# Shared expert of three of eight batches: its products moved from step zero to step six, its down product and sum to the tail

## The chip, the cores and the metric

The kernel runs on one core of a Trainium2 chip. Its engines are TensorE (PE in the profile, its weight loads PEld), VectorE (DVE), ScalarE (ACT), GpSimd (POOL) and SyncE (SP), which here only issues DMAs. They run side by side and wait for one another by semaphores. The metric is the time of one execution on the device in microseconds (us); lower is better.

## The reference

Eight batches of 256 rows with 128 features go through one layer. What is computed, cut to what matters:

```python
xn = layernorm(x)
# attention branch, 16 heads of 64, causal
q, k, v = project(layernorm(xn) * gamma_in)
attn = softmax(mask(q @ k.T))
out = attn @ v
adj = clip(attn + eye, 0, 1); deg = adj.sum(-1)
feats = v
for l in range(2):                       # "layer1", "layer2"
    feats = gelu(adj @ (feats @ gnn_w[l] + gnn_b[l]) / deg + feats)
out = out + feats @ lin_w + lin_b
attention = layernorm(out @ Wo) * gamma_out
# feed-forward branch
shared = (silu(xn @ Ws1) * (xn @ Ws3)) @ Ws2      # gate, up, down
routed = the two best of 8 experts for each row, weighed
x = x + attention + (shared + routed) / 3
```

The shared expert has 256 hidden features. It is the small part that the change moves.

## The kernel before, in words

The order of the work is written out by hand, engine by engine. The work is a sequence of eight batches of five kinds: `first`, `second`, `third`, four times `mid`, and `last`. The routed experts run as 39 blocks of 128 sorted rows. 7 of them lie in `third`, 8 in each `mid`. `first`, `second` and `last` have none: `first` normalises all rows and chooses the experts, `second` counts and sorts (GpSimd scatters the rows to HBM with 32 indirect DMAs), `last` gathers the results back (32 indirect DMAs) and combines them.

A batch has eight steps `s`, one for each pair of heads, and then a tail. Step `s` of a batch does, for different pairs: scores on TensorE (`scores`), mask and maximum on VectorE (`mask_scores`, ends in `negmax`), exponentials on ScalarE (`exps`, one call for each head), the diagonal on VectorE (`set_diagonal`, L1039), turning on TensorE (`turn`), copy on ScalarE (`copy_et`), and the product with the values and the first layer (`layer1`). `copy_vh` and `copy_qk` on ScalarE and `split_qk` on VectorE empty the projections.

In step six VectorE also scales and sums the first half of layer one (`scale_layer1`, L1060 and L1062), for which a gelu waits on ScalarE in step seven. The tail has the second half of it, layer two in two halves (`layer2`, `weigh2`, `scale_weigh2` L1263, `sum_layer2` L1270), two more bias sums (`bias_v` L1070, `bias_f1` L1078), and the output product (`stack`, `out`). GpSimd weighs the values in two halves (`weigh_values`, L691, L693, L696, 128x1024 each); it may start the first half when `norm_values(0)` of step five is done, but in `second` and `last` its own indirect DMAs stand ahead of it.

The shared expert of a batch is: on TensorE 12 matmuls for gate and up (L1470 to L1472 with `w_gate` and `w_up`), on ScalarE one tanh (L773), on VectorE two products (`hidden`, L1198 and L1202, which read PSUM), on TensorE the down product (L1572), on VectorE its sum with x (`add_down`, L1226) and a small memset that tells SyncE that `x_in` may be overwritten (`x_taken`).

The PSUM banks go round by the position of a product in the list of jobs modulo eight, so a job that moves also changes which earlier product each later one follows in its bank (`free_bank`).

Of the kernel before, what the change touches and what calls it, by code (L numbers as in the profile page):

```python
# [39 lines left out]
PAIRS = H // 2  # L40
# [13 lines left out]
EARLY = 8  # L54
KINDS = ("first", "second", "third", "mid", "last")
RUN = {"third": (IN_THIRD, 1), "mid": (PER_MID, 0)}
It = namedtuple("It", "kind r")

def block_at(kind, stage, s):  # L60

    many, lag = RUN.get(kind, (0, 0))
    n = s - stage - lag
    return [n] if 0 <= n < many else []

def product_jobs(kind):

    jobs = []
# [5 lines left out]
    for s in range(PAIRS):  # L75
# [12 lines left out]
        jobs += bturn(s)  # L88
        if s == 0:
            jobs += [("gate_up", 0), ("up", 0)]  # L90
# [3 lines left out]
        if s == 1 and not first:  # L94
            jobs.append(("out_turn", 0))
        if s == 2:
            jobs.append(("down", 0))
# [11 lines left out]
    jobs += two("turn", PAIRS - 1)  # L109
    jobs += bturn(8) + bup(8) + two("layer1", PAIRS - 1) + bdown(8)  # L110
    jobs += two("layer2", 0) + bup(9) + two("weigh2", 0) + bdown(9) + two("layer2", 1)
    if more:
# [101 lines left out]
def build(nc, x, gamma_in, Wq, Wk, Wv, gnn_w, gnn_b, lin_w, lin_b, Wo, gamma_out,  # L214
# [6 lines left out]
    with ExitStack() as ctx:  # L221
# [179 lines left out]
        def _(sp):  # L401
# [26 lines left out]
            def next_x(b, n):  # L428
                need(sp, b, "x_taken", 1)
                sp.dma_start(x_in[:], x_dram[n]).then_inc(once["x_loaded"], 16)  # L430
# [43 lines left out]

            next_x(It("first", None), 1)
            sp.wait_ge(once["o_w_split"], 2)
            place(wo_staged, slice(0, DH), slice(0, PAIRS), "o_w_placed")
            for n in range(2):
                need(sp, It("first", None), "lin_split", n + 1)
                place(lin_staged[n], slice(DH, P), slice(4 * n, 4 * n + 4), "lin_placed")  # L480
            leave_result(It("second", None), 0, 16)
            next_x(It("second", None), 2)
# [3 lines left out]
            last = It("last", None)  # L486
# [227 lines left out]
        def _(act):  # L714
# [138 lines left out]
            def batch(b):  # L853
# [9 lines left out]
                for s in range(PAIRS):  # L863
# [13 lines left out]
                    bx(s)  # L877
                    if s == 0:
                        tanh(b)
# [56 lines left out]
        def _(dve):  # L936
# [362 lines left out]
            def batch(b):  # L1299
# [8 lines left out]
                for s in range(PAIRS):  # L1308
# [4 lines left out]
                    if s == 2 and not first:  # L1313
                        finish_norm(b)
                    if s == 3:
                        add_down(b)
# [8 lines left out]
                    if s + 2 < PAIRS:  # L1325
                        split_qk(b, s + 2)
                    if s == 0:
                        hidden(b)
# [52 lines left out]
                norm_values(b, 1, link)  # L1381
                by(10)
                if more:
                    need(dve, b, "xt_copied", 1)
                    turned_by_dve(bank("x_turn", 0, b.kind)).then_inc(sem["xt_split"], 1)
# [306 lines left out]
```

## Time and profile before

| | us |
|---|---|
| three runs | 619.78, 621.51, 622.05 |
| median | 621.51 |
| the profiled execution, its own time | 621.74 |
| its span in the trace | 619.8 |
| PE busy in the span | 546.9 |
| DVE busy | 470.8 |
| ACT busy | 433.8 |
| POOL busy | 216.4 |

The profiled execution's time has 1.9 us outside the span. Times in the trace count from the start of the span. By the diagonals of VectorE, `first` runs its steps from 22 us on, `second` from 102 us, `third` from 181 us and `last` from 547 us; each batch's tail follows its step seven. The granted clock of TensorE is given as a share of 2.4 GHz: 1.00 is 2.4 GHz, 0.50 is 1.2 GHz.

### The profile page before, as it was taken

The numbers are of one execution on the slowest core, as the hardware profiler recorded it, in microseconds if no ns is written. First come the engines' busy times: TensorE is split into PE (matmuls) and PEld (weight loads), VectorE is DVE, ScalarE is ACT, GpSimd is POOL, SyncE is SP. The second block draws the span as 40 slices with busy tenths as digits, with TensorE's granted clock in tenths as the row PEclk, the third lists the DMA queues.
The fourth block names the chain that finished last, engine by engine and source line by source line (L and its number), as shares of the span: only waits on it lengthen the run. The fifth ranks groups of instructions, "written<-read, shape, count | busy, mean of one in ns | idle before, by whom it ended". The sixth has DMA issues, their size and how long they took to land.

```text
span 619.8 us, 13798 instructions
## 1 busy us (share of the span) xinstructions
PE 546.9 (88%) x4574; PEld 491.3 (79%) x4574; DVE 470.8 (76%) x1552; ACT 433.8 (70%) x1247; POOL 216.4 (35%) x171
## 2 busy tenths in 40 slices
PE   3889778888599998999989999999989999899763
PEld 3778667777588988799978998889978899888653
DVE  4698967986768777767877778577786677776985
ACT  4688656696378865888559884788757886589641
POOL 3343240488932404004211034013040140837880
PEclk9999999999699999999999999999999999999998
DMA  7434000111022214013040222203130121104301
GB/s 235 130 102 81 19 0 2 31 45 39 14 88 79 73 40 128 2 52 103 19 120 10 78 74 60 74 19 96 50 104 27 48 82 39 34 15 115 82 1 34
DMA packets 51989, 37.89 MB, mean 61 GB/s; under 512 B 6225, under 2 KB 49617, under 8 KB 51665
## 3 DMA queue, kind: packets, MB, share of 16 engines
q1 hardware_dynamic: 49296, 32.04, 18.3%
q0 software_dynamic: 2048, 4.20, 2.3%
q8 instruction: 38, 0.62, 0.4%
q10 hardware_dynamic: 576, 0.79, 0.4%
q14 instruction: 31, 0.25, 0.1%
HBM read 25.73 MB, written 9.18 MB: 56 GB/s over the span
## 4 chain that ended last, share of the span: by engine, by line
PE 51%; DVE 21%; ACT 13%; issue 10%; POOL 1%; DMA 1%; SPq 1%; DVEq 0%; POOLq 0%; ACTq 0%
PE psum L1470 6%; PE psum L1501 6%; ACT work L752 4%; PE psum L1472 4%; PE psum L1471 4%; PE psum L1581 4%; PE psum L1553 3%; PE psum L1557 3%; PE psum L1558 3%; PE psum L1559 3%; DVE h L1078 3%; PE psum L1596 2%; PE psum L1507 2%; PE psum L1625 2%; DVE of_t_lo L1031 2%
## 5 line engine op out<-in xcount | busy, mean ns | idle before, releaser
L752 ACT ACTIVATE work<-work,negmax 128x128 f32<-128x128 f32 (+1 forms) x256 | 114.1, 451 | 17.0 <-DVE negmax L1019 16.5
L691 POOL TENSOR_TENSOR vh<-vh,mx 128x1024 f32<-128x1024 f32 x16 | 31.9, 1991 | 181.0 <-DVE mx L1054 180.9
L1039 DVE COPY_PREDICATED work<-ident,D 128x512 f32<-128x512 uint32 x64 | 50.2, 784 | 18.6 <-issue 18.3
L1557 PE MATMUL psum<-vh,et 128*128 128x130 f32 x256 | 51.5, 283 | 14.4 <-ACT vh L762 5.6
L826 ACT CAST of_t_hi<-psum 128x512 fp32r<-128x512 f32 x64 | 36.0, 588 | 37.9 <-PE psum L1596 37.8
L1031 DVE TENSOR_TENSOR of_t_lo<-psum,of_t_hi 128x512 fp32r<-128x512 f32 x64 | 42.8, 686 | 24.6 <-ACT of_t_hi L826 24.4
L757 ACT COPY et<-psum 128x384 f32<-128x384 f32 x128 | 56.0, 500 | 0.2 <-PE psum L1553 0.2
L1557 PEld LDWEIGHTS psum<-vh,et 128*128 128x128 f32 x256 | 39.1, 191 | 19.6 <-issue 10.3
L1016 DVE CUSTOM_DVE_ANT_0 work<-psum,mask 128x256 f32<-128x256 f32 x128 | 53.7, 420 | 0.0
L1553 PE MATMUL psum<-ident,work 128*128 128x128 f32 x384 | 52.6, 273 | 0.8 <-DVE work L1039 0.8
L1596 PE MATMUL psum<-ident,l 128*128 128x128 f32 x256 | 39.8, 281 | 14.1 <-DVE f L1263 9.8
L632 POOL TENSOR_TENSOR rstd<-var_eps,minus_half 128x2 f32<-128x2 f32 x7 | 5.0, 712 | 132.9 <-DVE var_eps L957 132.9
L1470 PE MATMUL psum<-of_t_hi,o_w_lo 128*128 128x256 f32 x128 | 41.3, 323 | 10.9 <-DVE of_t_lo L1031 10.6
L1558 PE MATMUL psum<-vh,et 128*128 128x130 f32 x256 | 49.8, 276 | 0.0
L1559 PE MATMUL psum<-vh,et 128*128 128x130 f32 x256 | 49.6, 275 | 0.0
L752 ACT ACTIVATION_READ_ACCUMULATOR work<-work,negmax 128x1 f32 x256 | 49.4, 193 | 0.0
L762 ACT COPY vh<-psum 128x512 f32<-128x512 f32 x64 | 37.8, 591 | 16.5 <-PE psum L1472 16.5
L1026 DVE TENSOR_TENSOR qk_lo<-psum,qk_hi 128x384 fp32r<-128x384 f32 x64 | 35.3, 552 | 15.5 <-ACT qk_hi L744 15.4
L1553 PEld LDWEIGHTS psum<-ident,work 128*128 128x128 f32 x384 | 43.9, 141 | 3.8 <-issue 3.5
L767 ACT COPY l<-psum 128x260 f32<-128x260 f32 x128 | 41.8, 374 | 5.6 <-PE psum L1559 5.6
L696 POOL TENSOR_TENSOR l<-l,vh 128x1024 f32<-128x1024 f32 x16 | 43.8, 2735 | 1.3
L1581 PE MATMUL psum<-et,f 128*64 128x256 f32 x256 | 41.8, 388 | 1.9 <-ACT f L798 1.9
(236 smaller groups left out, 1774.3 us busy)
## 6 DMA issues: line engine op xcount, KB each, us to landing
blk<-in_L_ffn_We SPq DMA_DIRECT2D x117, 128.0 KB, 2.2
xb<-xs SPq DMA_DIRECT2D x39, 64.0 KB, 1.8
ys_rows<-yb SPq DMA_DIRECT2D x39, 64.0 KB, 1.6
xs<-f SPq DMA_DIRECT2D x2, 1024.0 KB, 5.7
x_in<-in_L_attn_x SPq DMA_DIRECT2D x8, 128.0 KB, 2.1
res<-yx SPq DMA_DIRECT2D x7, 128.0 KB
blk<-res SPq DMA_DIRECT2D x7, 128.0 KB
out<-blk SPq DMA_DIRECT2D x7, 128.0 KB, 2.2
```

The costliest lines, as they stand in the source:

```text
L752: nc.scalar.activation(e, e, ACT.Exp, bias=negmax[:, h, t:t + 1], scale=1.0, accum_out=D[:, h, t:t + 1]).then_inc(sem["exp_done"], 1)
L757: nc.scalar.copy(et[:, h, :], src[:, 0:3 * P]).then_inc(sem["et_copied"], 1)
L1016: V.tensor_tensor_reduce(ex[:, h % 4, 1:3, :].rearrange("p k j -> p (k j)"), src[:, P:3 * P], mask1[:], 1.0, MASKED, ALU.add, ALU.max, mx[ ...
L1031: V.tensor_tensor(of_t[1][:, p % STACKS, :], bank("stack", p, b.kind), plain(of_t[0][:, p % STACKS, :]), ALU.subtract).then_inc(sem["stack ...
L1039: V.copy_predicated(ex[:, r:r + 2, 0:3:2, :], ident[:].bitcast(U32).unsqueeze(1).unsqueeze(1).to_broadcast([P, 2, 2, P]), bc(D[:, 2 * p:2 ...
L1470: pe.matmul(out, a_at(a[1]), b_at(b[0]), start=start, stop=False)
L1553: ins = pe.transpose(dst[:, k * P:(k + 1) * P], ex[:, i % 4, k, :], ident[:])
L1557: pe.matmul(dst[:, 0:VHW], et[:, i, 0:P], vh[:, 0, i, :], start=True, stop=True)
L1558: pe.matmul(dst[:, VHW:2 * VHW], et[:, i, P:2 * P], vh[:, 0, i, :], start=True, stop=False)
L1559: ins = pe.matmul(dst[:, VHW:2 * VHW], et[:, i, 2 * P:3 * P], vh[:, 1, i, :], start=False, stop=True)
L1581: pe.matmul(dst[rows, at:at + T * P], f1[:, 0, h, :], et[:, h, 0:2 * P], start=True, stop=False)
L1596: ins = pe.transpose(dst[:, (2 * j + t) * P:(2 * j + t + 1) * P], of[:, 2 * i + j, t, 0:2 * DH], ident[:])
```

## The change

In the batches `first`, `second` and `last` the products of gate and up, the tanh and the two products of `hidden` stand in step six and not in step zero. Their down product stands behind the last products of layer one, ahead of layer two, and not in step two. `add_down` stands in the tail behind `norm_values(1)` and the by-copies, ahead of the split of the next turned x, and not in step three. `third` and `mid` keep all of it. On SyncE the load of batch two's x, which waits for `x_taken` of `first`, stands behind the DMAs that place the output weights.

```diff
+SHARED_AT = {"first": 6, "second": 6, "last": 6}
+def shared_at(kind):
+    return SHARED_AT.get(kind, 0)
...
-        if s == 0:
+        if s == shared_at(kind):
             jobs += [("gate_up", 0), ("up", 0)]
...
-        if s == 2:
+        if s == shared_at(kind) + 2:
             jobs.append(("down", 0))
...
     jobs += bturn(8) + bup(8) + two("layer1", PAIRS - 1) + bdown(8)
+    if shared_at(kind) + 2 == PAIRS:
+        jobs.append(("down", 0))
     jobs += two("layer2", 0) + bup(9) + two("weigh2", 0) + bdown(9) + two("layer2", 1)
...
-            next_x(It("first", None), 1)
             sp.wait_ge(once["o_w_split"], 2)
             place(wo_staged, slice(0, DH), slice(0, PAIRS), "o_w_placed")
...
+            next_x(It("first", None), 1)
...
-                    if s == 0:
+                    if s == shared_at(b.kind):
                         tanh(b)
...
-                    if s == 3:
+                    if s == shared_at(b.kind) + 3:
                         add_down(b)
...
-                    if s == 0:
+                    if s == shared_at(b.kind):
                         hidden(b)
...
                 by(10)
+                if shared_at(b.kind) + 3 > PAIRS:
+                    add_down(b)
```

The lines of the changed kernel are 8 higher than before from SyncE on and 10 higher on TensorE. On VectorE, in step zero of `second`, `hid` is the pair, `rows` the counting of the experts. Before:

```order
L1039 COPY_PREDICATED work<-ident,D 128x2x2x128
L1026 TENSOR_TENSOR qk_lo<-psum,qk_hi 128x384
L1198 SCALAR_TENSOR_TENSOR hid<-hid,psum 128x512
L1202 TENSOR_TENSOR hid<-hid,psum 128x512
L1159 COPY rows<-psum 128x256
L1166 SCALAR_TENSOR_TENSOR rows<-ones_r,rows 128x128
```

and in the changed kernel at the same place:

```order
L1047 COPY_PREDICATED work<-ident,D 128x2x2x128
L1034 TENSOR_TENSOR qk_lo<-psum,qk_hi 128x384
L1167 COPY rows<-psum 128x256
L1174 SCALAR_TENSOR_TENSOR rows<-ones_r,rows 128x128
L1175 TENSOR_REDUCE rows<-rows 128x8
```

The copy of the ranks follows the split of q and k directly. On VectorE, in steps six and seven of `last`, `l` and `h` are the scaling and the sum of layer one, `work<-ident,D` is the diagonal of step seven and `blk<-rows` the combining of the routed results. Before:

```order
L1019 TENSOR_SCALAR negmax<-mx 128x4
L1060 TENSOR_TENSOR l<-l,rG 128x2x8x64
L1062 TENSOR_TENSOR h<-l,h 128x2x512
L946 MEMSET carrier 128x1
L1039 COPY_PREDICATED work<-ident,D 128x2x2x128
L1237 SCALAR_TENSOR_TENSOR blk<-rows,weight,blk 128x128 x16
```

and in the changed kernel:

```order
L1027 TENSOR_SCALAR negmax<-mx 128x4
L1206 SCALAR_TENSOR_TENSOR hid<-hid,psum 128x512
L1210 TENSOR_TENSOR hid<-hid,psum 128x512
L1068 TENSOR_TENSOR l<-l,rG 128x2x8x64
L1070 TENSOR_TENSOR h<-l,h 128x2x512
L954 MEMSET carrier 128x1
L1047 COPY_PREDICATED work<-ident,D 128x2x2x128
```

The pair now stands between `negmax` and the scaling of layer one. On ScalarE, in step six of `last`, `work,D` are the exponentials of one tile of a head and `vh`, `l`, `et` the copies of values, layer one and turned attention. Before:

```order
L762 COPY vh<-psum 128x4x128
L752 ACTIVATE work,D<-work,negmax 128x128
L752 ACTIVATE work,D<-work,negmax 128x256
L752 ACTIVATE work,D<-work,negmax 128x128
L752 ACTIVATE work,D<-work,negmax 128x256
```

and in the changed kernel:

```order
L770 COPY vh<-psum 128x4x128
L760 ACTIVATE work,D<-work,negmax 128x128
L760 ACTIVATE work,D<-work,negmax 128x256
L781 ACTIVATE hid<-psum 128x512
L760 ACTIVATE work,D<-work,negmax 128x128
L760 ACTIVATE work,D<-work,negmax 128x256
```

The tanh stands behind the first head's exponentials and ahead of the second head's.

## Rows read from the trace of the kernel before

**Rows 1.** The page, busy time of each engine and share of the span.

```profile
PE 546.9 (88%) x4574; PEld 491.3 (79%) x4574; DVE 470.8 (76%) x1552; ACT 433.8 (70%) x1247; POOL 216.4 (35%) x171
```

**Rows 2.** Busy us by stretch: PE, PEld, DVE, ACT, POOL, granted clock, DMA share.

```profile
41.90:64.10 22.20, 22.12 (x174) 19.14 (x174) 20.12 (x87) 18.96 (x64) 7.78 (x5) 1.00 0.52 100
102.30:108.90 6.60, 4.39 (x31) 3.74 (x31) 5.02 (x15) 4.57 (x15) 0.00 (x0) 0.85 0.00 1
153.70:162.80 9.10, 2.00 (x16) 1.80 (x16) 8.87 (x9) 1.63 (x3) 8.70 (x4) 0.74 0.00 0
162.80:168.40 5.60, 5.60 (x27) 5.60 (x28) 2.94 (x4) 2.68 (x6) 4.77 (x5) 0.50 0.04 12
577.20:590.40 13.20, 8.63 (x78) 7.68 (x79) 12.96 (x26) 8.01 (x15) 11.35 (x9) 1.00 0.30 81
```

**Rows 3.** Timeline, DVE, step zero of first: start us, length us, instruction, [idle before].

```profile
23.70 0.56 DVE L1026 TENSOR_TENSOR qk_lo<-psum,qk_hi 128x384 fp32r<-128x384 f32 x1 [0.72 <-ACT qk_hi L744]
25.97 0.69 DVE L1198 SCALAR_TENSOR_TENSOR hid<-hid,psum 128x512 f32<-128x512 f32 x1 [1.71 <-ACT hid L773]
...
27.37 0.87 DVE L1085 BATCH_NORM_STATS2 r_stats<-rows 128x6 f32<-128x128 f32 x4
```

**Rows 4.** Timeline, DVE, step zero of second.

```profile
103.43 0.56 DVE L1026 TENSOR_TENSOR qk_lo<-psum,qk_hi 128x384 fp32r<-128x384 f32 x1 [0.35 <-ACT qk_hi L744]
...
106.20 0.42 DVE L1159 COPY rows<-psum 128x256 f32<-128x256 f32 x1
```

**Rows 5.** Timeline of PE, gate and up of last; one line's durations (min/median/max), down.

```profile
545.32 0.28 PE L1470 MATMUL psum<-xn_t_hi,w_gate_lo 128*128 128x256 f32 x1
...
546.73 0.40 PE L1470 MATMUL psum<-vh_w_hi,xa_t_lo 128*128 128x512 f32 x1
...
L1572 PE MATMUL psum<-w_down,hid x64: 273/275/275, 37.0 to 557.6; 128*128 128x128 f32 x64
```

**Rows 6.** Timelines, ACT and DVE, step zero of last.

```profile
548.42 0.59 ACT L773 ACTIVATE hid<-psum 128x512 f32<-128x512 f32 x1
548.90 0.40 ACT L752 ACTIVATE work<-work,negmax 128x128 f32<-128x128 f32 x1
...
549.68 0.20 ACT L752 ACTIVATION_READ_ACCUMULATOR work<-work,negmax 128x1 f32 x1
...
550.45 0.73 DVE L1039 COPY_PREDICATED work<-ident,D 128x512 f32<-128x512 uint32 x1
```

**Rows 7.** Timelines, ACT and DVE, step six of last and the tail.

```profile
575.83 0.39 ACT L752 ACTIVATE work<-work,negmax 128x128 f32<-128x128 f32 x1
...
574.74 0.17 DVE L1019 TENSOR_SCALAR negmax<-mx 128x4 f32<-128x4 f32 x1
...
577.22 0.73 DVE L1039 COPY_PREDICATED work<-ident,D 128x512 f32<-128x512 uint32 x1
...
577.85 4.78 DVE L1237 SCALAR_TENSOR_TENSOR blk<-rows,weight,blk 128x128 f32<-128x128 f32 x16
...
586.36 2.82 DVE L1062 TENSOR_TENSOR h<-l,h 128x1024 f32<-128x1024 f32 x1
```

**Rows 8.** Timeline, POOL, tail of last: the first weighing of values.

```profile
585.86 2.23 POOL L691 TENSOR_TENSOR vh<-vh,mx 128x1024 f32<-128x1024 f32 x1
588.05 2.90 POOL L693 TENSOR_TENSOR l<-l,negmax 128x1024 f32<-128x1024 f32 x1
591.03 3.05 POOL L696 TENSOR_TENSOR l<-l,vh 128x1024 f32<-128x1024 f32 x1
```

**Rows 9.** Timelines, DVE and POOL, tail of second.

```profile
150.87 5.13 DVE L1270 TENSOR_TENSOR h<-h,f 128x1024 f32<-128x1024 f32 x1
...
151.11 1.93 POOL L691 TENSOR_TENSOR vh<-vh,mx 128x1024 f32<-128x1024 f32 x1
152.98 1.92 POOL L693 TENSOR_TENSOR l<-l,negmax 128x1024 f32<-128x1024 f32 x1
```

**Rows 10.** Timelines of first: DVE, diagonal of step seven; PE, first stack product.

```profile
64.51 2.71 DVE L1039 COPY_PREDICATED work<-ident,D 128x512 f32<-128x512 uint32 x1
...
84.64 0.66 PE L1596 MATMUL psum<-ident,l 128*128 128x128 f32 x4 [2.69 <-DVE f L1263]
```

## The prediction

> **What bounds the kernel now.** I read the page first, then the busy time of each engine by stage, then the rows of VectorE, ScalarE and GpSimd around the places that the change touches. Over the whole span TensorE is busy 88% and VectorE 76% [rows 1], but that average hides three kinds of stretch. In the middle of a batch TensorE is nearly full: 22.12 of 22.20 us in steps three to six of batch one [rows 2]. At the start of batch two it is not: 4.39 of 6.60 us, while VectorE works 5.02 us and then goes on. In the tails TensorE waits: in batch two it is busy 2.00 of 9.10 us while VectorE and GpSimd are busy 8.87 and 8.70 us, and then it runs 5.60 us at a granted clock of 0.50. In the last batch VectorE is busy 12.96 of 13.20 us after step seven [rows 2]. So the question for each of the three batches is: what does VectorE gain at the start, and what does it pay in step six, seven and the tail? The five batches with routed blocks keep their order.
>
> **Starts: what goes.** VectorE's two shared products take 0.69 us each, but they also make it wait for the tanh.
> - Batch one: VectorE ends its split at 24.26, waits 1.71 us, and comes to the row statistics only at 27.37 [rows 3]. Without the pair they start at 24.2. The next diagonal needs the fourth head's exponentials on ScalarE, which lose the tanh and the wait ahead of it and end near 25.4, and the statistics take 1.5 us. That makes 25.8 for 28.8: -3.0 us. After it stand two waits for GpSimd whose phase can shift this by half a microsecond, so -2.5 to -3.6.
> - Batch two: the split ends at 103.99, the copy of the ranks starts at 106.20 [rows 4] and its product has long been there. Between it and the next diagonal everything is VectorE work on its own results, so all of it moves: -2.2 to -2.3 us. The bank that TensorE waited for there is no longer the ranks'. I take -2.3.
> - Last batch: the diagonal starts at 550.45, behind the pair; the exponentials it needs end at 549.88, and 0.48 us earlier without the tanh between (548.42 to 548.90) [rows 6]. So 549.4: -1.0 us.
> - Add_down in step three (0.4 us and its two small followers, 0.6 in all on VectorE) and the down product (8 matmuls of 0.275 us that overlap, 0.9 us of TensorE [rows 5]) go from steps three and two. TensorE is the full engine just behind, so I count nothing; bounds 0 and -0.6 each. Of the gate and up products, 1.41 us on TensorE (545.32 to 546.73 [rows 5]), none stood on the path at the start: VectorE did.
>
> Sum of the starts: -3.0 - 2.3 - 1.0 = -6.3 us.
>
> **Step six: what comes.** VectorE's order puts the pair ahead of the two wide sums of layer one. The tanh stands on ScalarE between the two heads' exponentials. In the last batch negmax ends at 574.91, the second head starts at 575.83 [rows 7], so the tanh would run 575.8 to 576.4; VectorE waits 1.5 us for it and then works 0.69 + 0.1 + 0.69. The diagonal of step seven, which starts at 577.22 [rows 7] right behind the sums, starts at 580.2: +3.0 us. Here TensorE pays 1.41 us and, ahead of layer two, 0.9 for down.
> - Batch one: the diagonal there took 2.71 us for 0.73 [rows 10], since GpSimd's weighing of values lay beside it. While VectorE waits for the tanh and reads PSUM, GpSimd gets through; of the 3.0 us I keep 0.5 for VectorE. TensorE's own 1.4 and down's 0.9 stand in its full stretch and the tail; about 0.4 is lost in waits that were there. +1.9 us at the first stack product (bounds +0.5 and +2.3).
> - Batch two: +0.5 on ScalarE (vh comes later), +0.9 for down, so about +1.3 us at the first sum of layer two. But there that sum took 5.13 us for 1.2, issued at 150.87 just before GpSimd's 151.11, and lost to two GpSimd operations in a row [rows 9]. GpSimd is bound by its scatters and does not move with it. If the sum is issued at 152.1, it gets its turn at the end of the first of them, near 153.0, and ends 154.2 for 156.0. This is how 586.36 went: it ended 1.1 us after GpSimd's first operation [rows 7, 8]. The following small ones and the wide sum behind them shift with it, about -2.1 us for the rest of the tail; add_down (0.6) fits in that. I take -2.1, by the nearest row; the other end is +0.6 (the same double loss, and the third weigh2 product, which now waits for add_down, runs late).
> - Last batch: VectorE is full from here, so +3.0 goes on in whole. Behind 16 products of the combine, 4.78 us from 577.85 [rows 7], come five operations, 5.1 us alone. Before, they started at 582.6 and met only GpSimd's first operation (589.2 = 582.6 + 5.1 + 1.5). GpSimd, bound by gathers, starts at 585.86 as before [rows 8], and VectorE's five now start at 585.6. They alternate with all three of GpSimd's (1.9 each when alone [rows 9]; the third shows 3.05 with VectorE's 1.2 in it): the fifth ends near 595.8, +6.6 for 589.2. So 3.6 us on top of the 3.0. Some of this would come back at the small operations after it, but gelu and TensorE hang on the fifth directly, and add_down loses one more turn: +0.3. TensorE now idles about 6.6 us between its second and third layer-two group. In the trace TensorE's 7.1 idle us before 162.8 were followed by 5.60 us at 0.50, the 1.2 GHz level [rows 2]; half of that, 2.8 us, is the most it costs; part lies beside VectorE, so 1.6. Tail of the last batch: 3.0 + 3.6 + 0.3 + 1.6 = +8.5 us. Bounds: +3.0 (no turn lost, clock kept) and +10.
>
> What these rows show of VectorE and GpSimd, each waiting out the other's whole operation, has a rule in the Trainium skill, SBUF — State Buffer, "Who interferes with whom": a VectorE instruction with two SBUF inputs contends with a GpSimd one that reads SBUF and the later fully blocks, one with a single SBUF input outside the two-port modes does not. The trace agrees where it can: the wide sums stretch to 2.82 and 5.13 us [rows 7, 9], the pair on PSUM never left 0.69 us [rows 3]. It speaks against this change: the pair itself is never blocked, but it pushes five blockable ones under GpSimd. The same rule says whoever starts first has the pair; by that alone the sum issued at 150.87 would have won against 151.11. The trace disagrees there, and the measured row decides.
>
> **SP.** The load of the second x now waits for a sum in the tail, but stands behind the placing of the output weights, and batch two needs it only in its own tail. The third batch's x and first blocks stand behind the scatters anyway. Nothing.
>
> **Sum.** Batch one -3.0 + 1.9 = -1.1; batch two -2.3 - 2.1 = -4.4; last -1.0 + 8.5 = +7.5. Together +2.0 us on the profiled execution's 621.74, 623.7; that execution lies 0.2 above the median of 621.51, so I forecast 623.5 us.
>
> **Rivals.**
> - The second tail gives nothing back (slower). For it: one of the observed meetings was lost twice, and nothing in the rows says why. Batch two is then -2.3 + 0.3 = -2.0 for -4.4: 625.9 us, and up to 628 if TensorE's idle in the first tail, 2.69 us now [rows 10] and about 3.4 then, also ends at 1.2 GHz.
> - The starts are not worth what I count (slower). The steps after them have ScalarE and TensorE nearly full, so another engine may take over after half of the 6.3 us: +3.1, 626.6 us. Against it: in batches one and two VectorE's rows are back to back up to step two.
> - The last batch loses no turns (faster). The mechanism is the meeting at 585.6: if VectorE's five run ahead of GpSimd's first, as they do when GpSimd comes even a little later, only the +3.0 is left and TensorE's idle stays short. Last batch +2.0 for +7.5: 618.0 us. It decides from a loss in the last tail under 4 us. Against it: GpSimd is back to back there and took its turn each time.
> - The change does nothing at all: 621.5, only if all the waits moved but ended at the same releasers. The rows of VectorE's order speak against it, and it lies in the forecast's range.
>
> **Chances.** Forecast 0.48, second tail 0.28, starts 0.12, last batch without lost turns 0.12. The forecast's own range is 621.5 to 625.5. What a measurement of this kernel tells from no change is about 0.5%, 3.1 us: faster is below 618.4, slower above 624.6. Of the forecast 0.14 lies above 624.6, of the two slower rivals 0.27, of the faster one 0.11 below 618.4: faster 0.11, same 0.48, slower 0.41. Range 619.5 to 627.5: it takes in the slower rivals and the clock, and leaves out part of the faster one.
>
> **What would show it.** In the profile after: the second diagonal of the three batches 3.0, 2.3 and 1.0 us closer to its batch's start; VectorE idle about 1.5 us before the pair in step six; the diagonal of step seven 3 us late in batches two and last and only slightly in batch one; the wide sum in the second tail near 2 us long; in the last tail two or three wide sums of 2.5 to 3 us beside GpSimd's three, and half clock behind them. If the last batch, from its first diagonal to the end, is not 6 to 9 us longer, the forecast's largest term is wrong; if batch two is not 4 us shorter, the second is.

## The result, and the profile after

The changed kernel takes 623.90 us, median of 7 runs (623.11 to 626.28), for 621.14 us before (7 runs, 619.75 to 622.05). The ratio is 1.0061, 95% interval 1.0043 to 1.0079: 3.8 us slower by the ratio (2.7 to 4.9). The ratio is just outside the 0.5% that the forecast took for no change; the median in microseconds is just inside it (slower was above 624.6). The forecast was 623.5 us, +2.0 us.

The profiled execution of after took 626.28 us, the highest of its seven, with a span of 624.3 us; that of before 621.74 us with a span of 619.8. The two traces are thus 4.5 us apart where the medians are 2.8 apart. In the rows shown a line of VectorE, ScalarE or GpSimd has a number 8 higher than before, one of TensorE a number 10 higher; in the kernels of the experiments it is up to four more.

The page of after; the columns are as in [rows 1]:

```profile
PE 552.0 (88%) x4574; PEld 494.1 (79%) x4574; DVE 469.3 (75%) x1552; ACT 433.3 (69%) x1247; POOL 213.6 (34%) x171
```

| us | before | after | difference |
|---|---|---|---|
| first: step zero to one | 6.52 | 3.33 | -3.2 |
| first: step six | 7.40 | 9.88 | +2.5 |
| first: whole batch | 80.1 | 80.2 | +0.1 |
| second: step zero | 6.57 | 4.28 | -2.3 |
| second: step six | 4.36 | 7.38 | +3.0 |
| second: from step seven to third's start | 42.91 | 39.27 | -3.6 |
| second: whole batch | 78.8 | 75.6 | -3.2 |
| third and the four middle ones | 365.5 | 365.7 | +0.2 |
| last: step zero | 3.88 | 2.87 | -1.0 |
| last: step six | 4.35 | 7.38 | +3.0 |
| last: from step seven to the end | 42.59 | 48.00 | +5.4 |
| last: whole batch | 73.2 | 80.7 | +7.4 |

**The start of batch one**, VectorE's timeline, answers to [rows 3]: start us, length us, instruction, [idle before].

```profile
23.66 0.56 DVE L1034 TENSOR_TENSOR qk_lo<-psum,qk_hi 128x384 fp32r<-128x384 f32 x1 [0.72 <-ACT qk_hi L752]
24.13 0.86 DVE L1093 BATCH_NORM_STATS2 r_stats<-rows 128x6 f32<-128x128 f32 x4
...
25.53 0.74 DVE L1047 COPY_PREDICATED work<-ident,D 128x512 f32<-128x512 uint32 x1
```

The wait of 1.71 us and the pair are gone, and the next diagonal follows at 25.53, 3.3 us after the one of step zero (22.20).

**Step six and the tail of the last batch**, VectorE; answers to [rows 7]:

```profile
572.54 0.69 DVE L1206 SCALAR_TENSOR_TENSOR hid<-hid,psum 128x512 f32<-128x512 f32 x1 [1.53 <-ACT hid L781]
573.33 0.69 DVE L1210 TENSOR_TENSOR hid<-hid,psum 128x512 f32<-128x512 f32 x1
573.94 1.22 DVE L1068 TENSOR_TENSOR l<-l,rG 128x1024 f32<-128x1024 f32 x1
575.19 1.23 DVE L1070 TENSOR_TENSOR h<-l,h 128x1024 f32<-128x1024 f32 x1
576.35 0.73 DVE L1047 COPY_PREDICATED work<-ident,D 128x512 f32<-128x512 uint32 x1
576.97 4.83 DVE L1245 SCALAR_TENSOR_TENSOR blk<-rows,weight,blk 128x128 f32<-128x128 f32 x16
581.72 1.22 DVE L1078 TENSOR_TENSOR h<-vh,b_row 128x1024 f32<-128x1024 f32 x1
582.85 2.94 DVE L1086 TENSOR_TENSOR h<-f,b_row 128x1024 f32<-128x1024 f32 x1
...
585.98 2.66 DVE L1068 TENSOR_TENSOR l<-l,rG 128x1024 f32<-128x1024 f32 x1
588.68 3.08 DVE L1070 TENSOR_TENSOR h<-l,h 128x1024 f32<-128x1024 f32 x1
```

The wait for the tanh is 1.53 us, and the diagonal comes right behind the two wide sums. Of the five operations behind the combine, three are long; they alternate with GpSimd's three. Where one engine waits out a whole operation of the other, this text says that it loses a turn. GpSimd's rows answer to [rows 8]:

```profile
582.38 2.32 POOL L699 TENSOR_TENSOR vh<-vh,mx 128x1024 f32<-128x1024 f32 x1
584.67 2.89 POOL L701 TENSOR_TENSOR l<-l,negmax 128x1024 f32<-128x1024 f32 x1
587.64 3.04 POOL L704 TENSOR_TENSOR l<-l,vh 128x1024 f32<-128x1024 f32 x1
```

TensorE waits through all of it. Its timeline, and the windows (columns as in [rows 2]; seventh figure the granted clock) of that stretch, of the first tail and of the second:

```profile
593.00 1.13 PE L1591 MATMUL psum<-et,f 128*64 128x256 f32 x4 [6.38 <-ACT f L806]
```

```profile
83.69:86.10 2.41, 2.41 (x12) 2.41 (x13) 0.64 (x1) 0.59 (x1) 0.59 (x1) 0.50 0.00 0
154.67:164.91 10.24, 8.71 (x39) 8.41 (x40) 6.99 (x13) 2.29 (x6) 9.08 (x7) 0.50 0.06 19
593.00:598.41 5.41, 5.41 (x32) 3.88 (x32) 4.77 (x7) 0.59 (x1) 3.52 (x2) 0.50 0.00 0
```

After 6.38 us of idle TensorE runs these 32 matmuls at 0.50, the 1.2 GHz level, and takes 5.41 us.

**The tail of batch two**, VectorE and then GpSimd, answers to [rows 9]:

```profile
149.74 2.99 DVE L1278 TENSOR_TENSOR h<-h,f 128x1024 f32<-128x1024 f32 x1
```

```profile
147.84 1.93 POOL L699 TENSOR_TENSOR vh<-vh,mx 128x1024 f32<-128x1024 f32 x1
149.72 1.92 POOL L701 TENSOR_TENSOR l<-l,negmax 128x1024 f32<-128x1024 f32 x1
151.72 3.05 POOL L704 TENSOR_TENSOR l<-l,vh 128x1024 f32<-128x1024 f32 x1
```

The sum of layer two takes 2.99 us for 5.13. It is issued 0.02 us after GpSimd's second operation and loses to that one alone, not to two: it ends 1.09 us behind the end of the second (151.64), as it did before (154.90 there, and the sum ended at 156.00). GpSimd's first operation comes 3.3 us sooner than before. Of that 2.5 us were there when its scatters began, behind VectorE's work of the batch's start, and 0.8 came on the way. The first scatter before, and after:

```profile
118.61 1.23 POOL L643 DMA_INDIRECT xs<-rows,slots  x1 [0.18 <-issue]
```

```profile
116.11 1.23 POOL L651 DMA_INDIRECT xs<-rows,slots  x1 [0.19 <-issue]
```

The first stack product of batch one, answers to [rows 10]:

```profile
83.69 1.11 PE L1606 MATMUL psum<-ident,l 128*128 128x128 f32 x4 [3.39 <-DVE f L1271]
```

It comes 0.95 us sooner, and takes 1.11 us for 0.66: the stretch behind it is at 0.50.

### The profile page after: what moved, and what is told of

The parts are those of the page before. It is cut to its first block, busy times and chain, and to the rows that moved or that the text cites. A ratio compares the mean times of both kernels' runs of the same rounds, so it can differ in the third digit from the quotient of the medians.

```text
span 624.3 us, 13798 instructions
## 1 busy us (share of the span) xinstructions
PE 552.0 (88%) x4574; PEld 494.1 (79%) x4574; DVE 469.3 (75%) x1552; ACT 433.3 (69%) x1247; POOL 213.6 (34%) x171
## 4 chain that ended last, share of the span: by engine, by line
PE 53%; DVE 19%; ACT 13%; issue 10%; POOL 1%; DMA 1%; SPq 0%; DVEq 0%; POOLq 0%; ACTq 0%
PE psum L1511 6%; PE psum L1480 5%; ACT work L760 4%; PE psum L1482 4%; PE psum L1591 4%; PE psum L1481 4%; PE psum L1563 4%; PE psum L1567 4%; PE psum L1568 3%; PE psum L1569 3%; PE psum L1599 3%; DVE h L1086 3%; PE psum L1517 2%; PE psum L1606 2%; DVE of_t_lo L1039 2%
## 5 line engine op out<-in xcount | busy, mean ns | idle before, releaser
L760 ACT ACTIVATE work<-work,negmax 128x128 f32<-128x128 f32 (+1 forms) x256 | 114.0, 451 | 15.4 <-DVE negmax L1027 15.0
L1047 DVE COPY_PREDICATED work<-ident,D 128x512 f32<-128x512 uint32 x64 | 48.1, 752 | 19.1 <-issue 18.8
L1591 PE MATMUL psum<-et,f 128*64 128x256 f32 x256 | 43.7, 404 | 6.4 <-ACT f L806 6.4
L824 ACT COPY work<-psum 128x512 f32<-128x512 f32 x32 | 18.8, 588 | 39.4 <-PE psum L1593 39.4
```

The costliest lines, as they stand in the source:

```text
L760: nc.scalar.activation(e, e, ACT.Exp, bias=negmax[:, h, t:t + 1], scale=1.0, accum_out=D[:, h, t:t + 1]).then_inc(sem["exp_done"], 1)
L1047: V.copy_predicated(ex[:, r:r + 2, 0:3:2, :], ident[:].bitcast(U32).unsqueeze(1).unsqueeze(1).to_broadcast([P, 2, 2, P]), bc(D[:, 2 * p:2 ...
L1591: pe.matmul(dst[rows, at:at + T * P], f1[:, 0, h, :], et[:, h, 0:2 * P], start=True, stop=False)
```

## The experiments

Twelve kernels, each timed beside the kernel before. Ratios are to before, with the 95% interval; in microseconds, 0.001 is 0.62.

### One batch at a time

```diff
-SHARED_AT = {"first": 6, "second": 6, "last": 6}
+SHARED_AT = {"first": 6}                 # only_first
+SHARED_AT = {"second": 6}                # only_second
+SHARED_AT = {"last": 6}                  # only_last
+SHARED_AT = {"first": 6, "second": 6}    # first_second
```

> Only the first batch has its shared expert in step six; batches two and last keep it in step zero. Theory (what the start gives, the tail takes): the second diagonal comes 3.0 us sooner, step six is 2.5 us longer, GpSimd's weighing comes out 0.95 us sooner at the first stack product, and TensorE, after 3.4 us of idle, runs the stretch behind at 1.2 GHz and gives that 0.95 back: 0 us, ratio 0.998 to 1.002. Rival one (the forecast's own -1.1): ratio 0.998, with the clock kept. Rival two (each of the three moves costs alike, a third of the measured 3.8 us, since TensorE has 2.3 us more work in a full stretch): +1.3 us, ratio 1.002.

Measured: 0.9980 (0.9966 to 0.9993), -1.2 us. Theory took 0, which lies outside the interval, though the edge of its range touches it; the forecast's own -1.1 fits. The rival of equal costs falls. What misled the theory is the clock. It compared one trace of before, whose first tail ran at full clock, with one of after, whose first tail did not. In the traces of only_second and only_last the first batch is the code of before, and the half clock is there too, at 84.00:86.00 (windows of only_second, then of before):

```profile
84.00:86.00 2.00, 2.00 (x11) 2.00 (x10) 0.59 (x1) 0.59 (x1) 0.33 (x1) 0.50 0.00 0
```

```profile
84.00:86.00 2.00, 1.36 (x12) 1.36 (x13) 0.63 (x2) 0.59 (x1) 1.24 (x1) 1.00 0.00 0
```

From step seven to batch two the unmoved batch one takes 37.82 us with the clock kept, 38.95 and 38.64 without; the moved one 37.78 without. Batch one as a whole, compared at the same clock over the traces of the other runs too: with 3.4 us of half clock in its tail it takes 79.7 to 80.2 us moved (only_first, first_second, filler_last, after) and 80.8 to 81.2 unmoved (only_second, only_last, down_late_last); with the clock kept 79.3 moved (mid_gap, weigh_first_base) and 80.1 unmoved (before). That is about the -1.1. Two traces of the moved one had 6.8 us of half clock (mid_last and weigh_first, 80.9 and 80.7 us) and have no unmoved partner.

> Only the second batch has its shared expert in step six. Theory: -2.3 us at the start, +3.0 in step six, and the tail shorter by about 4 us, since the first wide sum of layer two (5.13 us before, stretched by two GpSimd operations) is stretched by less and its third weigh2 product comes sooner: -3.2 us, ratio 0.994 to 0.996. Rival one (the tail gives nothing back): -2.3 + 3.0 = +0.7 us, ratio 1.001. Rival two (each move costs alike): +1.3 us, ratio 1.002.

Measured: 0.9932 (0.9916 to 0.9947), -4.2 us. Theory holds, somewhat exceeded; both rivals fall. The sum is again 3.00 us long. Batch two takes 74.1 us in this trace for 75.6 in that of after: its tail has 3.42 us of half clock for 10.24.

> Only the last batch has its shared expert in step six. Theory: -1.0 us at the start, +3.0 in step six, +5.4 behind it: three wide VectorE operations of 2.6 to 3.1 us beside GpSimd's three, and TensorE's third and fourth layer-two group at 1.2 GHz after 6.4 us of idle: +7.4 us, ratio 1.011 to 1.013. Rival one (lost turns are an accident of phase, since the batch starts elsewhere than in the changed kernel): +2.0 us, ratio 1.003. Rival two (each move costs alike): +1.3 us, ratio 1.002.

Measured: 1.0104 (1.0090 to 1.0119), +6.5 us; a little under theory's 1.011 to 1.013; in its trace the last batch takes 80.2 us for 73.2. Rival one falls: three turns are lost here too (2.93, 2.66 and 3.08 us), so they are no accident of phase.

> Batches one and two have the shared expert in step six, the last has it in step zero as before. Theory (costs add by batch, 0 - 3.2, +0.6 in the third tail): -2.6 to -3.2 us, ratio 0.995 to 0.996, the changed kernel's whole loss lies in the last batch. Rival one (what the second batch gains is lost again by the third batch's tail or the middle ones): 0, ratio 1.000. Rival two (each move costs alike): +2.5 us, ratio 1.004.

Measured: 0.9945 (0.9928 to 0.9961), -3.4 us, 617.56 us. The changed kernel's whole loss lies in the last batch. The three batches moved alone make -1.2 - 4.2 + 6.5 = +1.1 us, all together made +3.8, and these two -3.4 for -5.4. Part of the difference is in the third batch, whose code no kernel changes: from step seven on it takes 35.19 us in only_second and 36.29 in first_second, where TensorE waits for the load of a routed block:

```profile
215.42 0.30 PE L1506 MATMUL psum<-ident,xb 128*128 128x128 f32 x1 [1.08 <-DMA blk<-in_L_ffn_We]
```

In only_second it does not wait there. In every trace this stretch is 35.2 us (35.3 in gap_before) and that wait, which is 0.82 us in before and 1.40 in after. So what the second batch gains is partly lost where this load comes no sooner. That is one trace for each kernel; what sets the load's arrival, and the rest of the difference, which lies within the intervals (about 1 us for each kernel), stay open.

### Which part of the last batch's 7.4 us is what

**Where GpSimd's weighing stands.** In both kernels:

```diff
                 if b.kind == "last":
                     gather(range(5, EARLY), "gathered_a")
-                    gather(range(EARLY, TILES), "gathered_b")
...
                 weigh_values(0)
+                if b.kind == "last":
+                    gather(range(EARLY, TILES), "gathered_b")
                 weigh_values(1)
```

> The changed kernel; in the last batch GpSimd weighs the first half of the values (its three wide operations) behind the eighth gather and before the gathers of the second half, not behind them, so they lie in step six and the five wide VectorE operations of the tail meet only gathers. Theory (lost turns and the clock that follows them make most of the last batch's loss): the five end at about 587.0 for 591.8, TensorE's idle of 6.4 us shrinks to 1.5 and layer two's third and fourth product run at full clock: -4.8 - 1.6 = 617.5 us, ratio 0.994. Rival (the last batch pays for VectorE's own 3.0 us in step six and for the late products on TensorE, and turns only shift waits): at most the 1.5 us that a single lost turn is worth, 622.4 us, ratio 1.002.

Measured: 0.9988 (0.9971 to 1.0005), 619.48 us. The main part of theory holds: VectorE's five operations run alone,

```profile
579.44 1.22 DVE L1079 TENSOR_TENSOR h<-vh,b_row 128x1024 f32<-128x1024 f32 x1
580.57 1.22 DVE L1087 TENSOR_TENSOR h<-f,b_row 128x1024 f32<-128x1024 f32 x1
...
581.99 1.23 DVE L1069 TENSOR_TENSOR l<-l,rG 128x1024 f32<-128x1024 f32 x1
583.25 1.23 DVE L1071 TENSOR_TENSOR h<-l,h 128x1024 f32<-128x1024 f32 x1
```

5.0 us for 10.0, and from step seven to the end it takes 42.92 us for 48.00. But step six grew by 0.9 us beside the weighing, so 4.5 us came back where 6.4 were expected.

> Batches one and two moved, the last with its shared expert in step zero, and GpSimd's first weighing ahead of the second half of the gathers. It is the control for the run before. Theory: only one turn of 1.5 us was lost there: 617.6 - 1.5 = 616.1 us, ratio 0.992, and the distance between the two, which was 6.3 us, falls to about 1.5 to 2 us (the 3.0 of step six less the 1.0 of the start). Rival: both gain the same 1.5 us or nothing, and the distance stays 6 us.

Measured: 1.0008 (0.9996 to 1.0020), 621.23 us: 3.9 us slower than without the early weighing, by the ratios, where theory had -1.5. Theory was wrong here, and the trace says why. Without the pair and its wait VectorE reaches its wide sums of step six while GpSimd still weighs; the rows are VectorE's second sum, then GpSimd's:

```profile
572.06 3.09 DVE L1071 TENSOR_TENSOR h<-l,h 128x1024 f32<-128x1024 f32 x1
```

```profile
568.49 2.38 POOL L700 TENSOR_TENSOR l<-l,negmax 128x1024 f32<-128x1024 f32 x1
570.95 3.11 POOL L703 TENSOR_TENSOR l<-l,vh 128x1024 f32<-128x1024 f32 x1
```

Step six takes 7.10 us for 4.36, and a combine (four of the products `blk<-rows`) in the late part of the tail meets the second weighing, which now stands behind 16 gathers (4.49 us for 1.26). In weigh_first the pair filled just that time. The distance between the last batch moved and not, 7.2 us by the ratios, turned to -1.2 us: what decides is which operations meet, not the move.

**TensorE's clock.** The second weigh2 product of the last batch is computed six times:

```diff
-                    for j in range(4):
+                    for j in range(4 * (6 if b.kind == "last" and i == 1 else 1)):
+                        j = j % 4
```

> The changed kernel; in the last batch TensorE computes its second weigh2 product six times instead of once (the same result; 4.5 us more), which ends near 591.1 us, before VectorE reads it at 591.8, so that it idles some 2 us instead of 6.4 ahead of layer two's third product. Theory (idle time brings the half clock, and that costs on the path): the stretch 593.0 to 598.4 runs at full clock and 1.6 to 2.6 us come back: 621.3 to 622.3 us, ratio 1.000 to 1.002. Rival (the half clock lies beside VectorE's own work): 623.9 us, ratio 1.006. The fillers themselves cost nothing in either.

Measured: 1.0021 (1.0010 to 1.0032), 622.27 us: -2.5 us against the changed kernel by the ratios, -1.7 from step seven to the end in the trace. Theory holds: the rival's 1.006 lies outside the interval. Timeline of layer two's third product, and its window:

```profile
590.64 0.66 PE L1591 MATMUL psum<-et,f 128*64 128x256 f32 x4 [1.92 <-ACT f L806]
```

```profile
590.64:593.48 2.84, 2.84 (x32) 2.40 (x32) 2.73 (x7) 0.59 (x1) 0.95 (x1) 1.00 0.02 6
```

The same 32 matmuls take 2.84 us for 5.41. More work on TensorE makes the kernel faster here.

**The wait for the tanh.** In step six the pair goes behind the two wide sums:

```diff
-                    if s == shared_at(b.kind):
+                    if s == shared_at(b.kind) and s != 6:
                         hidden(b)
...
                     if s == 6:
                         scale_layer1(b, 0, link)
+                        if shared_at(b.kind) == 6:
+                            hidden(b)
```

> The changed kernel; in step six VectorE makes the shared pair behind the two wide sums of layer one, not ahead of them, so that the sums fill its wait for the tanh. Theory (the 3.0 us of step six are 1.5 of waiting and 1.5 of work): step six of batches two and last takes 5.9 us for 7.4. In batch one GpSimd's weighing hides half of it, -0.7. In the second tail the sum of layer two is issued 1.5 us sooner, just when GpSimd has begun its two operations, and ends where it ended: 0. In the last the five wide operations start 1.5 us sooner and two of them, not one, come before GpSimd's first: -1.5 - 2 = -3.5. Together -4.2: 619.7 us, ratio 0.997. Rival (the step is longer for TensorE's 1.4 us of products in it): step six stays 7.4 us and the time 623.9, ratio 1.006.

Measured: 0.9993 (0.9978 to 1.0007), 620.73 us: -4.2 us against the changed kernel by the ratios. The rival falls: step six takes 5.75 us for 7.38 in batches two and last. From step seven on, the last batch takes 44.97 us for 48.00. But the second tail takes 42.06 us for 39.27: the 1.6 us gained in step six are lost there, and 1.2 more. The sum, issued inside GpSimd's first operation, loses the rest of it and all of the second (VectorE, then GpSimd):

```profile
150.11 4.23 DVE L1278 TENSOR_TENSOR h<-h,f 128x1024 f32<-128x1024 f32 x1
```

```profile
149.45 1.93 POOL L699 TENSOR_TENSOR vh<-vh,mx 128x1024 f32<-128x1024 f32 x1
151.32 1.93 POOL L701 TENSOR_TENSOR l<-l,negmax 128x1024 f32<-128x1024 f32 x1
```

It ends 1.09 us after the second again. Theory had the total right, but by other parts: the 1.2 us that the second batch takes more are balanced by the third, which takes 71.7 us for 73.1, since TensorE does not wait for the block's load in this trace.

**The down product and its sum.** In the last batch only these two are late; gate, up and the pair stay in step zero:

```diff
-SHARED_AT = {"first": 6, "second": 6, "last": 6}
+SHARED_AT = {}
...
-        if s == shared_at(kind) + 2:
+        if s == 2 and kind != "last":
             jobs.append(("down", 0))
...
-    if shared_at(kind) + 2 == PAIRS:
+    if kind == "last":
         jobs.append(("down", 0))
...
-                    if s == shared_at(b.kind) + 3:
+                    if s == 3 and not last:
                         add_down(b)
...
-                if shared_at(b.kind) + 3 > PAIRS:
+                if last:
                     add_down(b)
```

> The kernel before, but in the last batch the down product stands ahead of layer two and its sum in the tail; the gate and up products, the tanh and the pair stay in step zero. Theory (of the last batch's loss, only add_down's own 0.6 us belong to these two; down's 1.06 us lie in TensorE's wait for the five wide operations): +0.3 to +0.6 us, ratio 1.0005 to 1.001. Rival (the late down product holds up layer two and with it everything behind): +1.1 to +1.7 us, ratio 1.002 to 1.003.

Measured: 1.0037 (1.0023 to 1.0051), +2.3 us: above both. From step seven to the end it is 44.94 us for 42.59. The down product itself costs 0.4 us, until the sum of layer two is issued. The rest is add_down's sum (L1234), 0.42 us long, that lets GpSimd's second weighing in first (VectorE, then GpSimd):

```profile
593.04 0.42 DVE L1234 SCALAR_TENSOR_TENSOR ffn<-psum,x_in 128x256 f32<-128x256 f32 x1
593.51 2.67 DVE L1086 TENSOR_TENSOR h<-f,b_row 128x1024 f32<-128x1024 f32 x1
```

```profile
593.18 1.91 POOL L699 TENSOR_TENSOR vh<-vh,mx 128x1024 f32<-128x1024 f32 x1 [0.32 <-DVE mx L1062]
```

In the kernel before, that wide operation started 0.09 us before the mx was ready for GpSimd (594.32), and took 1.22 us:

```profile
594.23 1.22 DVE L1078 TENSOR_TENSOR h<-f,b_row 128x1024 f32<-128x1024 f32 x1
```

### Why the sum lost to two operations in a row

Applied to the kernel before (the later counts of the same semaphore change with it):

```diff
                     pool.tensor_tensor(vo[:, :, hs], vh[:, :, hs, 0:DH], bc(heads_t(kV[:, hs]), DH),
-                                       ALU.mult)
+                                       ALU.mult).then_inc(sem["pool_chain"], 1)
+                    need(pool, b, "pool_chain", 2 * hf + 1 + chained)
```

> The kernel before, but between the first and the second of GpSimd's three wide operations of a weighing stands a wait for the first one's end, as there is already between the second and the third. Nothing is left out. Theory (VectorE gets in only where GpSimd pauses for a semaphore; that is why the sum in the second tail lost to two operations in a row): the sum of layer two there, 5.13 us long, takes 3.0 to 3.2, the second tail is 2 us shorter, and so is the kernel: ratio 0.996 to 0.997. Rival (it lost twice by where it was issued, 0.24 us ahead of the first, and a pause of 0.1 us changes nothing): 5.13 us and ratio 1.000.

Measured: 0.9985 (0.9968 to 1.0001), 620.19 us. For this sum the mechanism is as theory had it (VectorE, then GpSimd):

```profile
151.42 3.26 DVE L1280 TENSOR_TENSOR h<-h,f 128x1024 f32<-128x1024 f32 x1
```

```profile
151.67 1.92 POOL L699 TENSOR_TENSOR vh<-vh,mx 128x1024 f32<-128x1024 f32 x1
153.67 2.79 POOL L703 TENSOR_TENSOR l<-l,negmax 128x1024 f32<-128x1024 f32 x1
```

The sum is still issued 0.25 us ahead of the first, but now gets in behind it, and the second waits. The second tail takes 40.48 us for 42.91, and for the 42.5 us that it takes unmoved with the same 6.8 us of half clock (only_first, only_last, down_late_last): theory's 2 us. The kernel gained less, -0.9, and its interval reaches to no change. The added wait costs 0.1 us in each of the four middle batches (35.38 us from step seven on, for 35.26) and about as much in the last; what took the rest is not shown. It is also one trace.

### A middle step instead of step six

```diff
+SHARED_AT = {"first": 6, "second": 6, "last": 3}    # mid_last
+SHARED_AT = {"first": 6, "second": 3, "last": 3}    # mid_gap, with the wait of gap_before in batch two
```

> Batches one and two as in the changed kernel, but the last has its shared expert in step three, the down product in five and its sum in six. Theory (the tail pays for how late the five wide operations come against GpSimd's, whose gathers do not move, wherever the lateness arises): -1.0 us at the start, +2 to +3 in steps three to six, so the five start 1 to 2 us late against GpSimd and lose 1 to 3 us more than in the kernel with the last batch unmoved (617.6): 620 to 622 us, ratio 0.998 to 1.001. Rival (the tail pays because the products and sums stand next to it): the tail from step seven on takes 42.6 us as before, and the time is 618.6 to 619.6 us, ratio 0.995 to 0.997.

Measured: 0.9945 (0.9926 to 0.9964), 617.54 us. The rival's first half was right: from step seven on the last batch takes 42.64 us, as before. But it was reached another way than either said: steps zero to six take 30.9 us for 30.7, so the five do not come late at all. In step three VectorE waited 1.48 us for the next diagonal anyway; the pair takes much of that time (before, then mid_last):

```profile
564.00 0.73 DVE L1039 COPY_PREDICATED work<-ident,D 128x512 f32<-128x512 uint32 x1 [1.48 <-issue]
```

```profile
558.24 0.69 DVE L1206 SCALAR_TENSOR_TENSOR hid<-hid,psum 128x512 f32<-128x512 f32 x1 [0.81 <-ACT hid L781]
559.03 0.69 DVE L1210 TENSOR_TENSOR hid<-hid,psum 128x512 f32<-128x512 f32 x1
559.64 0.73 DVE L1047 COPY_PREDICATED work<-ident,D 128x512 f32<-128x512 uint32 x1
```

Step three is 0.6 us longer, and step six 0.8, where the sum of the down product now stands; together they use up the 1.0 us of the start. So the run does not tell lateness from place. Nor does the move to step three gain anything over leaving the last batch alone: 0.9945 is also the ratio of first_second.

> The first batch has its shared expert in step six, the second and the last in step three, and in the second batch alone GpSimd waits for the end of its first wide operation before it starts the second. Theory (the pair costs little where VectorE waits for the next diagonal anyway, and VectorE gets in at GpSimd's pauses): batch two keeps its 2.3 us of the start and pays 0.6 to 1.0 in steps three to six for 3.0, its sum of layer two is at most 3.3 us long; together 0.5 to 1.5 us under the kernel with the second batch in step six (617.5): 616.0 to 617.0 us, ratio 0.992 to 0.993. Rival (what step six cost in batch two was given back in step seven, where ScalarE had its table load and gelu ahead of time, so moving the pair wins nothing there): 617.5 to 618.5 us, ratio 0.994 to 0.996.

Measured: 0.9922 (0.9906 to 0.9938), 616.89 us, 4.8 us under the kernel before and 8.6 under the changed one by the ratios. The time is theory's, but its reason holds only in part. In the traces, steps three to six of batch two take 20.1 us for 20.8 in first_second (17.8 in before), so the middle step saves 0.7 us, not the 2 to 2.4 us of theory, and from step seven to the sum's issue it takes 12.7 us for 11.1. That is the rival's mechanism. It stands in ScalarE's rows of before, and then of after, batch two:

```profile
139.57 1.28 ACT L798 ACT_TABLE_LOAD   x1
140.86 1.06 ACT L798 ACTIVATE f<-h 128x1024 f32<-128x1024 f32 x1
```

```profile
137.55 1.28 ACT L806 ACT_TABLE_LOAD   x1
138.84 1.06 ACT L806 ACTIVATE f<-h 128x1024 f32<-128x1024 f32 x1
```

VectorE's diagonal of step seven is at 138.19 and 138.71. Before, the table load and the gelu came behind it, and VectorE waited for both; after, most of them lies in the time that VectorE spends on the pair. The sum took 1.72 us, but it was issued at 149.51, inside GpSimd's second operation (148.23 to 150.15), so the added wait behind the first did not let it in here. Against first_second (0.9945) and only_second (0.9932), which moves one batch alone, the intervals overlap.

## Why the prediction was right, and where it was not

The likeliest case came true, by its own steps in all but three places. That the times agree within 0.4 us, 623.9 for 623.5, is in part luck. The forecast's change was +2.0 us; measured are +2.8 by the medians and +3.8 (2.7 to 4.9) by the ratio, so the change was under-estimated by 1 to 2 us, and the base of the result, 621.14, lies 0.4 below the 621.51 from which the forecast started.

- **Starts, -3.0, -2.3, -1.0.** Measured -3.2, -2.3, -1.0. Add_down and down counted nothing at their old places, and rightly: step three is shorter by 0.5, 0.3 and 0.4 us in the three batches, step four longer by 0.4, 0.3 and 0.4.
- **Step six.** The tanh wait is 1.53 us, the step +3.0 in batches two and last, and +2.5 in batch one, as worked out.
- **Batch one, -1.1.** -1.2 when moved alone. The trace of after shows +0.1, mainly since its tail is at half clock and that of before is not; at the same clock batch one is 0.8 to 1.1 us shorter by the means of the traces. The forecast took the full clock in [rows 10] for a property of the code and made half clock a case of the rival only. It is a property of the execution: the same code ran its first tail at 0.50 in the three other traces of it (only_second, only_last, down_late_last), and so did gap_before, which adds a wait there.
- **Batch two, -4.4.** -4.2 alone, but -3.2 in the trace of after, with the same 10.24 us of half clock in the second tail as in before. So the near match of -4.2 is luck in part. The issue of the sum was forecast well: 152.1 on the clock of before; 149.74 is 47.3 us behind the batch's start, which with the 2.3 us of the start is 152.0. The step that failed is "GpSimd is bound by its scatters and does not move with it". The forecast left its first operation at 151.11 on that clock; it came 1.0 us sooner, at 150.1, as its scatters began 2.5 us sooner, 0.2 more than the start gained, and took 0.8 us less on the way. So the sum met the second operation, not the first, and ended at 155.0 on that clock, not at 154.2: 1.0 us back, not 2.1. The 1.0 us that the ratio has beyond the trace is about as wide as its interval; as far as the traces show, it goes with the clock, a term that the forecast did not have. With batch two in step six its tail had 3.4 us of half clock in five traces (74.1 to 74.5 us for the batch) and 10.2 in two (75.5 and 75.6, weigh_first_base and after); unmoved it had 6.8 in three (78.1 to 78.4) and 10.2 in before (78.8).
- **Who has the pair.** The rule of the Trainium skill, SBUF — State Buffer, "Who interferes with whom", that whoever issues first has the pair does not hold for GpSimd's second operation here: in only_first, only_last and down_late_last, as in before, the sum was issued 0.24 us ahead of the first and lost to both. For the first the prediction's reading was too strong, as an indirect DMA of GpSimd was still running when the sum was issued at 150.87:

```profile
150.13 0.96 POOL L643 DMA_INDIRECT xs<-rows,slots  x1 [0.30 <-issue]
```

- **Last batch, +7.5.** +7.4 in the trace, +6.5 alone. Start -1.0, step six +3.0. Lost turns 3.6: the five end 15.4 us behind the diagonal for 12.0, +3.5, shown by weigh_first to be turns. Half clock 1.6: the 32 matmuls take 2.6 us more than in filler_last, and from there to the end it is 31.3 us for 29.4 before, +1.9; the filler took 1.7 us off the tail (2.5 by the ratios). Add_down 0.3: its turn was lost in after too (L1086 at 595.22 takes 2.66 us), but VectorE then still waits 2.46 us for TensorE, so that it cost nothing visible. In down_late_last, where nothing covers it, the late down product and its sum cost 2.3 us together, 0.4 of them for the product. The forecast had this turn, but not its price where no wait covers it.
- **The rivals.** Of the slower rival's two halves, the second (the first tail at half clock) came about, the first did not. The starts were worth what was counted, so the second rival fell. The last batch lost its turns, so the faster one fell.

Not settled: why the sum of layer two does not get in between GpSimd's first and second operation, where L1086 does at both of its places in the changed kernel (582.85, 2.94 us, ends 1.09 us behind the first; 156.13, 1.95 us, 1.08 behind it). GpSimd does not wait for a semaphore there, so "VectorE gets in only where GpSimd pauses" is not shown as a rule; gap_before shows only that a pause lets this sum in. Nor is it settled why the clock of the same tail differs from one execution to the next.

## What to carry to other kernels

A step moved on a busy engine is paid where that engine is next waited for: look first for a step in which it waits anyway, as step three of the last batch, and check that the old place was worth leaving. There the old place cost no more; moving the second batch alone gave -4.2 us, as much within the intervals as any kernel here. Two engines that shut each other out cost whole operations, and 0.4 us in front can cost 1.4 behind; list what stands beside what on both, before and after the move, and ask what starts the other engine: GpSimd's scatters began 2.5 us sooner with VectorE's start, and the meeting was another one than forecast. And compare one trace with another only where TensorE's clock is the same in both.

## What the runs showed of the hardware

- A wide VectorE sum (1.22 us) beside GpSimd's three wide operations took 5.13 us in the traces of before, only_first, only_last and down_late_last, 4.23 in late_pair, 2.98 to 3.00 in after and six others, 3.26 in gap_before and 1.72 in mid_gap, and each time ended 1.08 to 1.09 us after an operation behind which GpSimd waited for a semaphore. For another wide operation, L1086, this does not hold. A wait of 0.08 us on GpSimd was enough to let it in one operation sooner (gap_before).
- Not only wide operations lose: mx<-l,negmax on VectorE, 128x16, takes 0.18 us alone (594.42 in after) and 1.87 beside GpSimd's third operation, in after:

```profile
152.93 1.87 DVE L1061 TENSOR_TENSOR mx<-l,negmax 128x16 f32<-128x16 f32 x1
```

- After 6.38 us of idle TensorE ran 32 matmuls in 5.41 us, after 1.92 us in 2.84. After 2.69 us it went on at full clock once (before) and at half clock for 3.42 us in only_second, in the same place of the same code. So the idle time alone does not tell.
